# Dummy matmuls on TensorE ahead of LN1's transposes and between attention and the FFN

### What does this kernel compute?

```python
def layer(x):                       # x: (8, 2048, 1024) float32
    x = x + attn(layernorm(x))      # 16 heads of 64, causal mask
    x = x + ffn(layernorm(x))
    return x

def attn(x):
    q, k, v = split(einsum('bsd,ndh->bnsh', x, W_qkv), 3)
    p = softmax(einsum('bnqh,bnkh->bnqk', q, k) / 8 + mask)
    out = einsum('bnqk,bnkh->bnqh', p, v)
    return einsum('bds,nhd->bsd', out.reshape(B, -1, S), W_out)

def ffn(x):
    h = relu(einsum('bsd,dw->bsw', x, w1) + b1)       # w1: 1024 x 4096
    return einsum('bsw,wd->bsd', h, w2) + b2
```

### Which lines change?

A helper `keep_awake(n, bank)` issues n matmuls of a 128x128 block of ones with 512 moving columns (the same block read four times) into a PSUM bank whose content is not in use; nothing reads the results. TensorE issues 40 as soon as VectorE has filled the block, before LN1's first transposes, 1 after each of the first three chunks' transposes and 3 after the fourth's; 7 before the last output block's first `o_tokens`, 14 after the attention, and 1 after each of LN2's four transposes ahead of the FFN. The block moves from memory that attention alone uses to memory that lasts.

```diff
+        ones_sb = sb("ones_sb", [128, 128], BF16)
...
-        ones_sb = asb("ones_sb", [128, 128], BF16)
...
+            def keep_awake(n, bank):
+                for _ in range(n):
+                    e.matmul(
+                        bankap(bank), ones_sb[:, :], AP(ones_sb, 0, [[128, 128], [0, 4], [1, 128]]),
+                        start=True, stop=True, skip_group_check=True)
+
+            e.wait_ge(dve_init, 1)
+            keep_awake(40, 5)
             e.wait_ge(cst_in, 16)
             for c in range(4):
                 ln1_transposes(c)
+                keep_awake(1 if c < 3 else 3, 5)
             for m in range(16):
                 qk_first(m)
...
-            e.wait_ge(dve_init, 1)
...
                     else:
+                        if what == "a" and i == 4 * NPAIR - 1:
+                            keep_awake(7, 0)
                         o_tokens(i, 0 if what == "a" else 1)
...
+            keep_awake(14, 0)
             for t in range(4):
                 e.wait_ge(dve_ln, TC + t + 1)
                 transposes(t, (6, 7, 2, 3)[t])
+                keep_awake(1, 0)
```

### What did one profiled run look like?

The page is one execution under the profiler, slowest core; times in us unless marked ns, Lnnn a source line. Parts: engine busy times, 40 slices in busy tenths (PEclk is TensorE's granted clock), DMA queues, the critical chain, the costliest instruction groups (busy, mean ns, idle before and its releaser), DMA issues.

```text
span 857.8 us, 21148 instructions; the slowest of 8 cores (846.2 to 857.8 us)
## 1 busy us (share of the span) xinstructions
PE 805.3 (94%) x9296; PEld 413.1 (48%) x9296; DVE 336.2 (39%) x621; ACT 325.3 (38%) x420; POOL 155.1 (18%) x245
## 2 busy tenths in 40 slices
PE   2999989989899998996999999999999999999998
PEld 1445445655455554664444444444444444444443
DVE  4660344454444643654653105530046410244200
ACT  3563579979799997894010000100000100000000
POOL 0133000445455552002140000400002100000000
PEclk9999999999999998996999999999999999999999
DMA  8999941488857673017644012441123411044010
GB/s 267 298 146 117 118 68 28 46 92 81 93 72 84 79 112 56 3 52 242 250 147 147 37 44 86 147 142 73 37 74 147 147 74 37 37 148 147 14 49 37
DMA packets 32987, 87.44 MB, mean 102 GB/s; under 512 B 6400, under 2 KB 15616, under 8 KB 27904
## 3 DMA queue, kind: packets, MB, share of 16 engines
q0 software_dynamic: 20224, 24.21, 24.2%
q1 hardware_dynamic: 12672, 61.89, 20.8%
HBM read 101.35 MB, written 25.17 MB: 147 GB/s over the span
## 4 chain that ended last, share of the span: by engine, by line
PE 89%; ACT 3%; issue 3%; DVE 2%; DMA 1%; DVEq 0%; SPq 0%; ACTq 0%
PE arena L639 26%; PE arena L663 26%; PE arena L456 11%; PE arena L539 9%; PE arena L513 7%; PE arena L412 5%; ACT p_sb L744 2%; PE arena L433 2%; PE arenab L390 2%; PE arena L560 1%; DMA x_sb<-x 1%; DVE obf_sb L815 1%; ACT lnf_sb L685 1%; PE arena L489 1%; DVE lntm_sb L770 0%
## 5 line engine op out<-in xcount | busy, mean ns | idle before, releaser
L744 ACT ACTIVATE p_sb<-arena 128x1024 bf16<-128x1024 f32 (+1 forms) x320 | 261.3, 913 | 33.2 <-PE arena L513 27.4
L639 PE MATMUL arena<-lnf_sb,wstage 128*128 128x512 bf16 x1024 | 225.5, 381 | 2.2 <-ACT lnf_sb L685 1.3
L639 PEld LDWEIGHTS arena<-lnf_sb,wstage 128*128 128x128 bf16 x1024 | 99.9, 98 | 121.7 <-issue 3.8
L456 PE MATMUL arena<-lnf_sb,wstage 64*128 64x512 bf16 x896 | 137.2, 385 | 2.5 <-issue 2.5
L896 DVE TENSOR_SCALAR h_sb<-arena,b1c_sb 128x512 bf16<-128x512 f32 x128 | 95.5, 746 | 107.2 <-PE arena L639 106.4
L539 PE MATMUL arena<-v_all,p_sb 64*128 64x65 bf16 x4352 | 113.9, 192 | 12.2 <-issue 9.5
L513 PE MATMUL arena<-qpair,kpair 64*128 64x512 bf16 (+3 forms) x640 | 114.4, 354 | 4.8 <-ACT p_sb L744 4.1
L663 PE MATMUL arena<-lnf_sb,h_sb 128*128 128x512 bf16 x512 | 115.7, 379 | 0.0
L663 PE MATMUL arena<-w2hi_sb,h_sb 128*128 128x512 bf16 x512 | 115.7, 379 | 0.0
L539 PEld LDWEIGHTS arena<-v_all,p_sb 64*128 64x128 bf16 x4352 | 91.4, 95 | 48.8 <-PE arena L539 17.6
L910 DVE TENSOR_TENSOR x_sb<-arena,x_sb 128x512 f32<-128x512 f32 x32 | 22.1, 692 | 198.6 <-PE arena L663 198.6
(11 more groups left out here) (49 smaller groups left out, 401.1 us busy)
## 6 DMA issues: line engine op xcount, KB each, us to landing
wstage<-w1b SPq DMA_DIRECT2D x32, 1024.0 KB, 4.8
x_sb<-x SPq DMA_DIRECT2D x16, 512.0 KB, 19.9
w2b<-w POOLq DMA_DIRECT2D x128, 64.0 KB, 2.8
y<-x_sb SPq DMA_DIRECT2D x32, 256.0 KB, 2.0
w1b<-w POOLq DMA_DIRECT2D x16, 256.0 KB
w1b<-w POOLq DMA_DIRECT2D x64, 64.0 KB
lnf_sb<-w2b SPq DMA_DIRECT2D x2, 2048.0 KB, 13.8
w2hi_sb<-w2b SPq DMA_DIRECT2D x2, 2048.0 KB, 22.2
```

Of the source, the lines that this page charges most:

```text
L456: mm = e.matmul(bankap(6 + isk), AP(wstage, r * 8192 + ((pair - 1) % 4) * 2048 + dc * 256 + isk * 128, [[8 * 1024, 64], [1, 128]]), lnf_sb ...
L639: mm = e.matmul(bankap(ww % 4, TF), AP(wstage, 4 * ((n // 4) % 2) * 1024 + dc * 512 + (ww % 4) * 128, [[8 * 1024, 128], [1, 128]]), lnf2_s ...
L744: at(e.activation(AP(p_sb, (n % NP) * 1024, [[NP * 1024, 128], [512, 2], [1, w]]), AP(arena, 2 * (n % 2) * 512 + off, [[AR, 128], [512, 2] ...
```

### What were the times without the change?

| | |
|---|---|
| time, median of three runs | 858.05 us |
| span of the profiled execution (slowest core, its own time) | 857.8 us |
| spans of the eight cores | 846.2 to 857.8 us |
| TensorE matmul busy | 805.3 us (94%) |
| VectorE / ScalarE / GpSimd busy | 39% / 38% / 18% |
| chain of waits: TensorE's share | 89% |
| mean granted TensorE clock of the eight cores | 0.982 to 0.994 |
| granted clock, 395 to 407 us / 408 to 410 us | 0.50 to 0.55 / 1.00 |
| granted clock, 0 to 60 us | 1.00 |

### Faster or slower?

The kernel needs nearly the same time, 0.27% less.

The changed kernel took 853.52 us (median of 20 runs) against 856.43 us for the kernel before (20 runs); the ratio is 0.9973, 95% interval 0.9961 to 0.9985, so about 2.3 us less. The profiled execution of the changed kernel spans 852.0 us on its slowest core, core 4.

A forecast was written before the change was run, and what follows sets the result against it. The prediction took TensorE to bound the kernel, busy for 94% of the span. Gains of 3.1 us at the start and 2.4 us before the FFN sum to 5.5 us, giving 852.6 us, range 849.5 to 856.5.

The forecast's parts named there:

- the 0.3%: The prediction's middle outcome for the whole kernel: time within 0.3% of before, chance 0.18, against faster 0.77 and slower 0.05.
- the two places: Where TensorE stands idle, the kernel's start and ahead of the FFN; slow running just behind them was to be won.
- the start: LN1's first transposes and the projection: full speed wins 3.1 us and 0.6 us, less 0.6 us for x, leaving 3.1 us.
- the sum: The forecast gain over the kernel: 3.1 us at its start plus 2.4 us ahead of the FFN, 5.5 us.
- the border: Attention's end to the FFN, granted clock 0.5 from about 395 to 407.5 us: full clock there counted as 2.4 us.
- The three terms: Ahead of the FFN: 1.9 us on its first 27 matmuls, 0.6 us on eight transposes, perhaps 0.2 us on output transposes.
- The way to slower: Forty and fourteen dummies stay slow, transposes start 4 and 3 us late, time about 862 us; slower had chance 0.05.

### Why the predicted time was right and its reasons were not

The forecast was 852.6 us in a range of 849.5 to 856.5; 853.5 us was measured. That the time was hit is luck: the forecast gain was 5.5 us and the measured one about 2.3, but the three executions of the kernel before that the forecast started from (858.05 us) lay 1.6 us above the median of twenty (856.43). What was gained came from elsewhere. The ratio, 0.9973, lies inside the 0.3% to which the forecast gave a chance of 0.18.

**The main cause: the program was moved against the blocks in which TensorE's instructions are fetched.** The forecast said that between the two places only work that follows TensorE's own progress stands, so that nothing changes there. That step failed. In attention TensorE waits for its own instructions, at ends of blocks of 256, for up to 4.4 us. The 46 dummies of the start move all later work by 92 instructions, so that the block ends fall on other work. With 92 waits that are over at once, and no dummy at all, the kernel took 852.7 us, ratio 0.9957 to the kernel before (0.9935 to 0.9979), and with dummies of 32 columns instead of 512, which keep no clock awake, 853.05 us, ratio 0.9965; the change itself has 0.9973. In the one profiled execution of each, the gaps fell from 11.3 us a core to 7.4 with the waits alone, and the stretches at the lower clock behind them from 9.4 us to none. Over all executions compared, the granted clock gives by estimate 17 and 11 us a core at the lower clock, over the whole kernel; at half speed these 6 us less are worth up to 3 us, so that the clock behind the stops may account for the whole gain of 2.5 us on the mean of the cores. How it divides between the stops themselves and the clock behind them is not shown.

**The start: 3.1 us forecast, 1.0 us less at the beginning of attention, nothing measurable at the end.** The mechanism was right: fourteen of the forty dummies were slow, as supposed, they ended at 13.1 us, and the projection ran at full speed. The size was read from one core, the slowest at this: its sixteen matmuls took 6.54 us, but on the eight cores of the same execution the first and the sixteenth stood 3.1 to 6.0 us apart, 4.4 on the mean, where 3.1 is full speed. Two cores had nothing to win. And the transposes fell to 0.61 us, not to the 0.45 of the sum. What was won then met the arrival of x: VectorE waited 5.17 us for the fifth chunk, and its transposes came at 28.2 us on core 4, set by that arrival. Of the 1.0 us, some 0.5 is there with 32-column dummies as well, which leave the projection slow. With the start's dummies full and the border's short, the cores averaged 845.8 us; with both short, 845.9.

**The border: 2.4 us forecast, 1.5 us lost.** The way to the FFN's first matmul became 0.45 us shorter, where 0.8 us was in the sum (the first transposes, for one, fell to 0.62 us instead of 0.45). The three terms, 1.9, 0.6 and 0.2 us, add up to 2.7; why 2.4 was counted is not said. The 1.9 us of the slow first matmuls were again those of one core; in the execution profiled before, four of the eight cores were already at full clock when the FFN began. And the sum had no term for what TensorE asks for when it is early. w1 has two places in memory; the third load can be asked for only when the first four blocks of columns are done, and it then stands behind 4 MB of w2 that are asked for at the end of attention, and what is left of the 4 MB asked for 3 to 4 us earlier. On core 4 of the changed kernel it landed 29.0 us after the later request (384.4 to 413.3 us), on a core of the kernel before 28.7 us after it (392.1 to 420.8 us), and on all cores that waited at that place, in both kernels, TensorE went on 26 to 29 us after that request. Being early only made the wait longer, 3.7 us against 2.1 on the mean, and on six of the eight cores the granted clock fell behind it (on core 4 to 0.57 for 4 us), so that the clock that the dummies had kept was lost 18 us after the FFN began. With the border's dummies full and the start's short, the cores averaged 847.4 us; with both short, 845.9, though the mean granted clock of those executions is 0.9973 and 0.9930: more time at the full clock, and a longer kernel. With that part of w2 asked for behind w1's loads, the changed kernel took 848.5 us and its first layer 56.9 us instead of 61.6; with short dummies and the same loads it took 849.6 us, and on the mean of the cores 844.4 instead of 843.2. So the awake clock, with that load out of its way, is worth about 1.2 us at both places together, with an uncertainty of about 1 us, not 5.5.

**The sum as it came out**, on the mean of the cores, which is steadier than the slowest one: 2.9 us won by the moved instructions (848.8 to 845.9 us with short dummies), nothing by the start, 1.5 us lost at the border, so 1.4 us won; measured for the change are 1.5 (848.8 to 847.3 us, two sets of runs), and 2.3 for the time of the slowest core.

**The way to slower** that was named, dummies that stay slow and hold up the transposes, did not occur: they ended 1.3 us ahead of the first transposes at the start, and the fourteen of the border were through ahead of LN2's. A load that the faster TensorE would run into was not among the ways named.

What stays open: why a block comes late at some ends and not at others (the trace shows its packet starting late, 4.7 us after the block ahead was entered against 1.1, where the DMA engines are full, but no run tests that), and what another shift than 92 would do. The shift was tried at this one size. Where the start's microsecond goes between the beginning of attention and the end was not isolated either.

### What carries over to other kernels?

When a change adds or removes instructions on an engine with a long unrolled program, look at gaps without a releaser and count the instructions up to them: a gain or loss in code that was not touched can be the move itself, and a run with as many empty waits tells it apart. Before a clock is kept awake, look at what the faster engine asks for next, here a load that stood behind 4 MB; the load's order was worth about 4 us with the clock awake and 1.5 without, the clock about 1.2 with the load out of its way, and a loss before. And read a clock's cost from all cores, since the slowest one of a profiled execution shows the most of it.

### What did the runs show of the hardware?

- TensorE stops at ends of blocks of 256 instructions when the next block is not there: in attention, around full DMA engines (a share of 0.94 to 1.26 at the four longest stops of one core), for 0.9 to 4.4 us, and it goes on 1.0 to 2.1 us after the block's packet of 16 KB has landed. That moving an untouched program by 92 instructions could be worth 2.5 us (848.9 to 846.4 us, mean of the cores) was not expected.
- Such a stop, or a wait of some 4 us for a load, is followed in many cases by a granted clock of 0.5 (1.2 GHz) for several microseconds: in the kernel before 9.4 us a core of attention ran at it, in the one with 92 waits none.
- At the start of the record the page's granted clock is 1.00 while the matmuls run at half speed: the weight loads of the dummies stand 0.43 us apart up to 7.4 us and 0.216 us from there on. There the durations have to be read, not the clock row. The Trainium skill, "TensorE: Matmul & The Clock Gate", section "Wait — 56ns, not 53.3ns?", gives 426.7 and 215.7 ns from start to start for 512 columns at the two clocks; the trace agrees with both.
